# A selective-scan kernel: the places of the side work between the scan tiles are changed

**Trace summary.** How to read it: one execution, slowest core, us unless ns; L and a number is a source line. 1 busy time by engine, 2 the same in 40 slices (tenths; PEclk the granted TensorE clock), 3 DMA queues, 4 the chain that set the end, 5 groups by cost and what they waited for, 6 DMA issues and landing times. The chain is left out here.

```text
span 7652.3 us, 143629 instructions
## 1 busy us (share of the span) xinstructions
PE 6888.8 (90%) x39999; PEld 4756.2 (62%) x39999; DVE 6625.8 (87%) x6510; ACT 6410.1 (84%) x10314; POOL 5895.9 (77%) x4917
## 2 busy tenths in 40 slices
PE   6979999999999999999999999999999999999997
PEld 4646666666666666666666666666666666666665
DVE  3259988988998898889889988988998898899888
ACT  1258888888888888888988888888888888888987
POOL 2148887888888788888888888888888788888875
PEclk9989999999999999999999999999999999999998
DMA  4111111111111111111111111111111111111112
GB/s 163 34 43 39 41 40 47 43 40 40 42 47 42 40 39 47 44 40 39 41 47 44 40 39 42 47 43 39 41 48 43 39 40 42 45 44 40 40 39 92
DMA packets 222613, 352.40 MB, mean 46 GB/s; under 512 B 43856, under 2 KB 78448, under 8 KB 221712
## 3 DMA queue, kind: packets, MB, share of 16 engines
q1 hardware_dynamic: 218048, 332.70, 14.8%
q0 software_dynamic: 3792, 10.38, 0.4%
HBM read 325.00 MB, written 17.98 MB: 45 GB/s over the span
## 5 line engine op out<-in xcount | busy, mean ns | idle before, releaser
L897 POOL TENSOR_TENSOR drive<-du,brep 128x512 f32<-128x512 f32 x4096 | 5537.7, 1382 | 702.9 <-DVE du L1140 461.2
L936 ACT ACTIVATE prod<-ps_r,cT 128x512 f32<-128x512 f32 x4096 | 2860.8, 700 | 344.2 <-PE ps_r L1244 341.9
L929 ACT ACTIVATE ps_d<-delta,cur 128x512 f32<-128x512 f32 x4096 | 2896.9, 710 | 252.6 <-DVE state L1090 241.4
L1244 PE MATMUL ps_r<-ident,state 128*128 128x128 f32 x16384 | 2543.4, 278 | 402.3 <-ACT prod L936 153.2
L1090 DVE TENSOR_TENSOR_SCAN state<-ps_d,carry,drive 128x512 f32<-128x512 f32 x2048 | 2500.5, 1262 | 283.6 <-ACT ps_d L929 283.4
L1090 DVE TENSOR_TENSOR_SCAN state<-ps_d,drive 128x512 f32<-128x512 f32 x2048 | 2404.4, 1206 | 329.1 <-ACT ps_d L929 309.0
L1251 PE MATMUL ps_y<-ident,prod 128*128 128x128 f32 x16384 | 2459.5, 274 | 28.1 <-ACT prod L936 25.8
L1244 PEld LDWEIGHTS ps_r<-ident,state 128*128 128x128 f32 x16384 | 1829.5, 141 | 849.9 <-ACT prod L936 416.3
L1251 PEld LDWEIGHTS ps_y<-ident,prod 128*128 128x128 f32 x16384 | 1923.4, 141 | 668.6 <-issue 584.2
L1291 PE MATMUL ps_r<-xm,w_inz_sb 128*128 128x512 f32 x1024 | 506.9, 618 | 48.6 <-ACT prod L936 48.6
L1283 PE MATMUL ps_r<-xm,w_inx_sb 128*128 128x512 f32 x1024 | 510.2, 621 | 35.7 <-ACT prod L936 28.1
(11 more groups left out here) (144 smaller groups left out, 4653.4 us busy)
## 6 DMA issues: line engine op xcount, KB each, us to landing
brep<-bc_dram SPq DMA_DIRECT2D x1024, 256.0 KB, 3.2
w_sb<-w SPq DMA_DIRECT2D x8, 1024.0 KB
w_all<-w SPq DMA_DIRECT2D x8, 1024.0 KB, 11.5
xb<-xs_dram SPq DMA_DIRECT2D x39, 128.5 KB, 2.1
w_all<-x SPq DMA_DIRECT2D x4, 1024.0 KB, 9.4
w_inx_sb<-w_in SPq DMA_DIRECT2D x8, 512.0 KB, 4.1
w_inz_sb<-w_in SPq DMA_DIRECT2D x8, 512.0 KB, 4.9
w_out_sb<-w_out SPq DMA_DIRECT2D x8, 512.0 KB, 3.9
```

The lines of the kernel that those rows point to most:

```text
L897: nc.gpsimd.tensor_tensor(drive[:, k % DRIVE, :], du[:, j, :], brep[:, n % BREP, :], ALU.mult).then_inc(drive_set, 1)
L929: nc.scalar.activation(ps_d[:, k % 2, :], delta[h][:, j, :], ACT.Exp, scale=cur[h][:, a:a + 1]).then_inc(decay_set, 1)
L936: nc.scalar.activation(prod[:, t, :], ps_r[:, item_place(U, h, kind, item), :], ACT.Copy, scale=cT[(h + 1) % 2 if item[1] == "prev" else h ...
L1244: last = nc.tensor.transpose(out[:, j * P:(j + 1) * P], state[STATE_IN[n]][:, j, t * P:(t + 1) * P], ident[:])
```

**Old kernel.**

| | before |
|---|---|
| median of 3 runs | 7655.07 us |
| the profiled execution's own time | 7654.07 us |
| its span in the profile | 7652.3 us |
| TensorE matmul busy | 6888.8 us (90%) |
| VectorE busy | 6625.8 us (87%) |
| ScalarE busy | 6410.1 us (84%) |
| GpSimd busy | 5895.9 us (77%) |
| mean granted TensorE clock | 0.994 |

**Task.**

```python
for i in range(8):                                   # x: (4, 1024, 256)
    xin, z = split(x @ W_in[i].T)                    # two times 512 channels
    xin = silu(causal_conv(xin, conv_w[i], conv_b[i]))   # 4 taps
    dt, B, C = split(xin @ W_x[i].T, [16, 32])
    delta = softplus(dt @ W_dt[i].T + b_dt[i])
    A = -exp(A_log[i])                               # (512, 16)
    h = h * exp(delta * A) + (delta * xin) * B       # step by step over the tokens
    y = sum_over_states(h * C) + xin * D_par[i]
    x = x + (y * silu(z)) @ W_out[i].T
out = x0 + nan_to_num(x) * silu(expert_mlp(x0))
```

**Change tried.** Only the tables of places change; every piece of work stays, with its operands, on its engine. The first overflow mark goes from place (1, 0) to (0, 0), and the four gates up by one place. The first x tile goes from (5, 0) to (4, 3), the fourth from (14, 3) to (10, 3), the z projections to later places, the first two delta projections and their exponential to earlier ones. The first residual add goes from (4, 3) to (4, 1), and the places where ScalarE leaves out an exponential and makes it up move from (4, 3)/(5, 2) and (15, 2)/(15, 3) to (0, 0)/(1, 2) and others.

```diff
--- before.py
+++ after.py
@@ -77,24 +77,24 @@
 TABLE = "natural_log_exp_and_others"
 
 
-RING_AT = {'CNT': (3, 2), 'O0': (4, 0), 'O1': (5, 1), 'XD': (4, 1), 'BC': (7, 3), 'DT0': (6, 0), 'DT1': (6, 2), 'DT2': (8, 1), 'DT3': (9, 2), 'Z0': (10, 3), 'Z1': (11, 2), 'Z2': (13, 2), 'Z3': (14, 0), 'X0': (5, 0), 'X1': (8, 3), 'X2': (10, 1), 'X3': (14, 3), 'C3': (17, 0)}
+RING_AT = {'CNT': (3, 2), 'O0': (4, 0), 'O1': (5, 1), 'XD': (4, 1), 'BC': (7, 2), 'DT0': (5, 2), 'DT1': (6, 1), 'DT2': (8, 0), 'DT3': (9, 2), 'Z0': (11, 1), 'Z1': (13, 1), 'Z2': (14, 2), 'Z3': (15, 0), 'X0': (4, 3), 'X1': (8, 3), 'X2': (10, 1), 'X3': (10, 3), 'C3': (17, 0)}
 SILU_AT = (4, 1)
-EXP_AT = [(7, 1), (10, 1)]
+EXP_AT = [(6, 3), (10, 1)]
 LN_AT = [(8, 3), (10, 3)]
-MARK_AT = [(1, 0), (1, 2)]
+MARK_AT = [(0, 0), (1, 2)]
 ALIVE_AT = (4, 0)
-ADD_AT = [(4, 3), (6, 0)]
-GATE_AT = [(1, 1), (1, 2), (1, 2), (1, 3)]
-SKIPY_AT = [(1, 1), (1, 3), (1, 3), (1, 3)]
-SOFT_AT = [(7, 3), (8, 3), (9, 1), (10, 1), (10, 3), (11, 1), (14, 1), (14, 2)]
-CONV_AT = [(5, 3), (6, 1), (6, 3), (7, 2), (10, 0), (11, 0), (12, 0), (12, 1), (15, 1), (17, 3), (18, 0), (18, 1)]
+ADD_AT = [(4, 1), (6, 0)]
+GATE_AT = [(1, 0), (1, 1), (1, 1), (1, 2)]
+SKIPY_AT = [(1, 1), (1, 2), (1, 3), (1, 3)]
+SOFT_AT = [(7, 2), (8, 3), (9, 1), (10, 1), (10, 3), (11, 1), (14, 1), (14, 2)]
+CONV_AT = [(5, 2), (6, 0), (6, 1), (6, 3), (10, 0), (10, 2), (12, 0), (12, 1), (15, 1), (17, 2), (17, 3), (18, 0)]
 DU_AT = [(14, 2), (15, 1)]
-HALO_AT = (3, 0)
-XM_AT = (6, 1)
+HALO_AT = (2, 3)
+XM_AT = (5, 3)
 PE_CONV = [3]
 DVE_CONV = [0, 1, 2]
-BOOST_AT = [(5, 2), (7, 0), (13, 2), (15, 3)]
-REST_AT = [(4, 3), (7, 1), (14, 0), (15, 2)]
+BOOST_AT = [(1, 2), (5, 2), (11, 2), (13, 2)]
+REST_AT = [(0, 0), (7, 0), (12, 1), (14, 0)]
 LEAD = 2
 CONV_ITEMS = [f"C{j}" for j in PE_CONV]
 DECAYS, at = {}, LEAD
```

**Estimate beforehand.** VectorE was taken to set the pace, nearly always busy but for waits on ScalarE's decays; 1.4 us a unit less waiting behind the silu block, 87 us over 62 units, and nothing elsewhere gave 7568 us, range 7500 to 7645.

**Effect.** Change in run time: -0.27%.

The changed kernel takes 7636.32 us (median of 10 runs, 7632.81 to 7638.86) against 7656.12 us of the kernel before (10 runs): a ratio of 0.9973, 95% interval 0.9963 to 0.9983. That is about 20 us, or 0.3 us a unit. The profiled execution took 7632.81 us.

What follows compares the result with a forecast made beforehand.

Steps and rivals of the forecast that it cites:

- the gain that was foreseen: Behind the silu block: about 1.4 us a unit less waiting by VectorE, 87 us over 62 units.
- Elsewhere I expect nothing: All places outside the stretch behind the silu block: no change in time expected, the unit's start included.
- 1.4 us a unit off the waits behind the silu block: ScalarE's catch-up after its silus: about 1.4 us of VectorE's 3.7 us of waits gone, 87 us over 62 units.
- The three waits there: VectorE's waits of 1.18, 1.45 and 1.09 us for ScalarE, behind by a place; about 1.4 of 3.7 us to go.
- VectorE's work was held to be only moved: Whole kernel: VectorE's work is only moved, so only its waits for decays, 592.4 us in 326 waits, can change.
- The feared wait of the gates: Unit's start: gates wait for the last turned-back state; with short reserve, 1 us a unit beyond the gain, 7720 us; slower 0.16.
- a thinner reserve: Unit's start: one decay fewer in hand; if too short, with the gates' wait, about 7720 us; slower had chance 0.16.
- The 5.8 us of waiting at the silu block: ScalarE's silu block leaves VectorE idle 1.03 and 4.77 us; claimed to remain, as moving the add only shifts its wait.
- ScalarE's 2.24 us stand for the convolution tile: Unit's start: this stand now meets one decay fewer in hand, but VectorE has gates and a mark to do; nothing expected.

**Why the prediction had the direction right and the size wrong.**

7568 us was predicted, 7636 us came: about a quarter of the gain, at the slow end of the range. That the time lies in the range is partly luck: a loss of 80 us and a gain of some 68 us, neither of them foreseen, nearly cancel, and the gain that was foreseen came to 40 us instead of 87.

- **The step that failed: "Elsewhere I expect nothing".** The prediction booked a gain in one stretch of a unit only, the one behind the silu block (the stretch in which ScalarE computes a unit's silus and no exponentials), and put all other places at nothing. What those places did is the main cause of the outcome. The z projections, moved to a unit's last places, make TensorE stand 2.19 us in every second unit for the copy of one z tile, and right behind that stand its granted clock falls to 0.50, 28 times. The next projection takes 3.68 us instead of 1.98, ScalarE gets its tile 1.7 us later, and VectorE waits 1.89 us at the next unit's first scan; the first overflow mark behind it, shifted by that, takes 0.3 us more in the mean. With the z projections and the fourth x tile put back alone the kernel took 7556.02 us, 80 us less; with the z tiles left late and the stand filled by computing one projection twice the falls were gone too, and the kernel took 7619.96 us in spite of the added work. The falls themselves are an estimated 47 of the 80 us: two units with the same stand and no fall lost 1.7 us less each in that stretch, and there were 28 falls. The rest is the stand and the longer start of the next unit. The Trainium skill, "TensorE: Matmul & The Clock Gate", section "HAM oscillation", describes a kernel that pays again and again because its TensorE waits between groups of matmuls; the trace agrees in that, with 28 falls to 0.50 where the kernel before has none. There the waits are for a DMA, here it is a PSUM bank not yet read.
- **The term that was mis-sized: 1.4 us a unit off the waits behind the silu block.** It measured 0.63 us. The three waits there did shrink, from 3.7 us to about 0.3 us in the unit shown, more than predicted. But the second residual add now waits for the second output projection, and the first convolution tap, one place earlier, meets GpSimd at work and takes 1.82 instead of 0.52 us. With that tap put back alone the time stayed at 7634.94 us, as VectorE waited for a decay in its place: ScalarE and TensorE bound the stretch, not the tap. The kernel before with only the moves behind the silu block took 7615.46 us, 40 us less and not 87.
- **The gain that was not seen: a unit's start.** It was held to be neutral, with the gates a risk, and VectorE's work was held to be only moved, so that only its waits could change. That premise failed: the same steps took other times at other places, 99 us more in all. With the z projections put back the start is 1.1 us a unit shorter, the larger half of what the change gives, and that is shorter work: the two overflow marks went from 1.14 and 1.43 us to 0.78 and 0.68 us. The second one ran into a GpSimd step before and runs with GpSimd idle after; the first runs beside GpSimd in both kernels, and what makes it shorter at its new place was not tried. The feared wait of the gates is real: with marks and gates moved alone it was 1.02 us a unit and left 7653.66 us, no gain. The pair of exponentials left out at (0, 0) and made up at (1, 2), which the prediction read only as a thinner reserve, takes that wait away; with it the kernel before went to 7604.56 us.
- **What held.** The 5.8 us of waiting at the silu block stayed (5.78); the prediction put all of it down to ScalarE's silus, but by its row the first part (1.03 us before, 3.26 after) is a wait for TensorE's output projection. ScalarE's 2.24 us stand for the convolution tile, feared as a cost, brought none: with the z projections put back the start gained all that the shorter marks give.

Per unit the parts add up: -1.1 (start) - 0.6 (behind silu) + 0.1 (the places between) + 0.92 + 0.41 (the late z projections) = -0.3 us, over 62 units some -17 us of the 20 measured. The stand is longer in every second unit by 0.9 us, and in just these units a softplus step of VectorE ahead of it (L1157) takes 2.14 us instead of 1.19; that this makes the difference was not tried. Why three of the 31 long stands had no fall stays open.

**What to carry to other kernels.**

When work of TensorE is moved to a thinly filled stretch, look at the granted clock of that stretch, and ask whose read frees the bank that it must wait for. A late copy by itself can be cheap: the units with the stand of 1.28 us took 2.37 us from (15, 2) to the next unit, as before, and some 0.2 us more in the next unit's start. The long stand with the slow clock behind it, and what both shift in the next unit, cost 80 us here. A gap on the engine that sets the pace is worth what the next engine behind it allows, so look for the second waiter before the whole gap is booked as gain. And two moves that look separate can be one: the earlier gates paid only together with the exponential left out ahead of them.

**What the runs showed of the hardware.**

- The granted clock fell from 0.99 to 0.50 behind stands of TensorE of 2.2 us, 28 times of 31, and behind none of the 30 stands of 1.28 us; it came back by itself after 3.41 us each time. With the stand filled by a repeated projection (0.47 us were left of it) the clock stayed at 1.00 in the unit shown, and one fall of 28 remained.
- A VectorE step that touches SBUF alone can take three to four times as long beside GpSimd: 0.52 us with GpSimd waiting, 1.49 us in one unit and 2.14 us in the next (the tap at 4196.96), both ending 0.28 us after the last of GpSimd's steps in a row (4085.31 and 4198.82). The Trainium skill, "SBUF — State Buffer", section "SBUF: two separate sides", has it that the port pair that the two engines share is an exclusive lock held for a whole instruction; the trace agrees, and the 2.14 us, with GpSimd's steps at 1.24 us each, say that the wait can outlast one of them.
- The scans, which read one operand from PSUM, did not stretch: 1.21 and 1.26 us in both kernels.
